# A GAT and message-passing network over 50,000 nodes: running sums stored to DRAM, and part of layer 2's weighting given to ScalarE

**Trace summary.** One profiled execution on the slowest core, in us unless ns is written; L12 is line 12 of the kernel. 1 busy time (PEld: TensorE's weight loads), 2 busy tenths in 40 slices (PEclk: granted clock), 3 DMA queues, 4 the chain that ended last, 5 costly groups with the idle time before them and its releaser, 6 DMA issues. The chain is left out here.

```text
span 3374.6 us, 58534 instructions
## 1 busy us (share of the span) xinstructions
PE 2673.2 (79%) x18015; PEld 2326.7 (69%) x18015; DVE 2581.3 (76%) x7197; ACT 1578.4 (47%) x3357; POOL 1555.1 (46%) x1490
## 2 busy tenths in 40 slices
PE   6667665355860002999999989999999999999999
PEld 2556554354430002999999979999999999999998
DVE  8555556887997785666666648888888898888887
ACT  1544543354432222444444435555555555555554
POOL 3555554730777735332332214444444444444443
PEclk7877888689985555999999989999999999999999
DMA  3666663464953442222222213333233333323332
GB/s 71 235 212 224 228 211 93 122 185 148 121 61 113 153 146 87 73 80 76 76 87 78 76 66 93 92 93 96 93 91 91 91 93 96 92 91 91 95 94 65
DMA packets 304796, 378.05 MB, mean 112 GB/s; under 512 B 100598, under 2 KB 242138, under 8 KB 303398
## 3 DMA queue, kind: packets, MB, share of 16 engines
q1 hardware_dynamic: 230870, 250.81, 24.1%
q0 software_dynamic: 73808, 125.88, 14.5%
HBM read 314.89 MB, written 194.32 MB: 151 GB/s over the span
## 5 line engine op out<-in xcount | busy, mean ns | idle before, releaser
L1789 POOL DMA_INDIRECT u_gb<-GS,u_idx x391 | 393.4, 1006 | 776.3 <-ACT u_gb L1879 709.6
L1926 PE MATMUL u_U_ps<-low,u_hT_hi 128*128 128x512 f32 x1564 | 428.9, 396 | 0.0
L1947 PE MATMUL u_O_ps<-low,u_uT_hi 128*128 128x256 f32 x3128 | 428.7, 279 | 0.0
L1510 POOL DMA_INDIRECT m_xin<-Xfull,m_idx x196 | 199.8, 1019 | 422.1 <-ACT m_xn L1631 358.8
L1947 PEld LDWEIGHTS u_O_ps<-low,u_uT_hi 128*128 128x128 f32 x3128 | 393.2, 188 | 0.0
L1899 ACT ACTIVATE u_xn<-u_xt,u_nmr,u_rstd 128x256 f32<-128x256 f32 x391 | 214.1, 595 | 333.9 <-DVE u_nmr L1829 331.6
L1926 PEld LDWEIGHTS u_U_ps<-low,u_hT_hi 128*128 128x128 f32 x1564 | 294.5, 188 | 72.0
L1847 DVE SCALAR_TENSOR_TENSOR u_uT_lo<-u_uT_ps,u_uT_hi 128x512 fp32r<-128x512 f32 x391 | 251.9, 686 | 88.5 <-ACT u_uT_hi L1905 84.9
L1905 ACT ACTIVATE u_uT_hi<-u_uT_ps 128x512 fp32r<-128x512 f32 x391 | 212.4, 595 | 153.8 <-PE u_uT_ps L1937 148.4
L1879 ACT ACTIVATE u_gb<-ub1r 128x512 f32<-128x512 f32 x391 | 225.5, 624 | 95.1 <-DVE u_ua L1859 84.8
L1926 PE MATMUL u_U_ps<-low,u_hT_lo 128*128 128x512 f32 x782 | 263.8, 418 | 2.5 <-DVE u_hT_lo L1841 2.5
(11 more groups left out here) (371 smaller groups left out, 7099.9 us busy)
## 6 DMA issues: line engine op xcount, KB each, us to landing
Xfull<-in_x SPq DMA_DIRECT2D x20, 2500.0 KB, 11.0
u_xt<-Xfull SPq DMA_DIRECT2D x195, 256.0 KB
out_dram<-u_ot SPq DMA_DIRECT2D x195, 256.0 KB, 2.8
GS<-m_gs SPq DMA_DIRECT2D x49, 512.0 KB, 4.4
F<-b_high SPq DMA_DIRECT2D x49, 260.0 KB, 3.6
b_fring<-by_dst SPq DMA_DIRECT2D x49, 256.0 KB, 3.3
H<-b_h SPq DMA_DIRECT2D x49, 256.0 KB, 2.0
b_fring<-H SPq DMA_DIRECT2D x49, 256.0 KB, 2.7
```

The costliest lines, as they stand in the source:

```text
L1510: pool.indirect_dma_start(out=xin[:, s, j, q, :], out_offset=None, in_=Xfull, in_offset=bass.IndirectOffsetOnAxis(ap=idx[:, s, j, q:q + 1] ...
L1789: pool.indirect_dma_start(out=gb[:, s, j, :], out_offset=None, in_=GS, in_offset=bass.IndirectOffsetOnAxis(ap=idx[:, s, j:j + 1], axis=0), ...
L1926: mm = pe.matmul(U_ps[j][:, :], hT[h_part][:, k, j * P:(j + 1) * P], uw1[w_part][:, k, :], start=((w_part, h_part) == PARTS[0] and k == 0) ...
L1947: mm = pe.matmul(O_ps[:, j * D:(j + 1) * D], uT[u_part][:, j, m, :], uw2[w_part][:, m, :], start=((w_part, u_part) == PARTS[0] and m == 0) ...
```

**Old kernel.**

| what | value |
|---|---|
| median of 3 runs | 3375.14 us (3368.45 to 3392.01) |
| the profiled execution | 3376.35 us, span 3374.6 us |
| layer 1, weighting of the first to the last pair | 606.8 to 801.7 us |
| layer 2, running sum of the first to the last pair | about 1016 to 1285.7 us |
| 720 to 800 us (layer 1): busy DVE, PE, ACT | 74.81, 43.32, 47.06 us of 80; 195 GB/s at a DMA share of 0.64 |
| 1044 to 1133 us (layer 2): busy DVE, POOL | 67.60, 70.41 us of 89; 132 GB/s at 0.43 |
| 1180 to 1284 us (layer 2): busy DVE, POOL | 86.20, 42.69 us of 104; 152 GB/s at 0.47 |
| DVE weighing of one 128x256 tile, layer 2 | 418 ns |

**Reference program.**

```python
def gat_conv(h, src, dst, W, al, ar, residual):
    feat = (h @ W).reshape(N, H, D)                     # H = 4 heads of D = 64
    el, er = jnp.sum(feat * al, axis=-1), jnp.sum(feat * ar, axis=-1)
    e = jax.nn.leaky_relu(el[src] + er[dst], NEG_SLOPE)
    ex = jnp.exp(e - jax.ops.segment_max(e, dst, num_segments=N)[dst])
    a = ex / jax.ops.segment_sum(ex, dst, num_segments=N)[dst]
    msg = feat[src] * a[:, :, None]
    rst = jax.ops.segment_sum(msg, dst, num_segments=N)
    if residual:
        rst = rst + h.reshape(N, H, D)
    return jax.nn.elu(rst).reshape(N, H * D)

h = jnp.maximum(_layernorm(x), 0.0)
x = x + gat_conv(gat_conv(h, ..., residual=False), ..., residual=True)
...   # then the message network and the update over all 50,000 nodes
```

**Patch.**

`cap` and its two additions per pair are gone, in both layers. Instead the queue stores every pair of running sums to a new DRAM table (`R1`, `R2`; 256 KB per pair), and at the end POOL gathers from it the one row per partition that is needed, into `rgot`. A slot of `acc` is reused after three pairs, so `add_even` now waits for the store of the pair three before. In layer 2 DVE weighs only the even tile of a pair; ACT weighs the odd one with four activations of 128x64, one for each head, and `add_odd` waits for it.

```diff
...
     H1 = dram("H1", [EDGES, D], F32)
+    R1 = dram("R1", [EDGES, D], F32)
+    R2 = dram("R2", [EDGES, D], F32)
     F2 = dram("F2", [EDGES + 1, FROW], F32)
...
             acc = t_("acc", [P, 3, 2, D])
-            cap = t_("cap", [P, D])
             ex = t_("ex", [P, 2, 2, D])
...
             rfix = t_("rfix", [P, D])
+            rgot = t_("rgot", [P, 2, D])
             hfix = t_("hfix", [P, D])
...
             (w_in, w_hi, w_lo) = ([sm(f"{n}{s}") for s in range(2)] for n in ("w_in", "w_hi", "w_lo"))
+            rgot_zero, rgot_in = sm("rgot_zero"), sm("rgot_in")
+            a_ready, odd_made = sm("a_ready"), sm("odd_made")
+            r_out = [sm(f"r_out{s}") for s in range(3)]
+            q_out = [sm(f"q_out{s}") for s in range(3)]
             r2_ready, f2_even, mw1e_in, mw1e_hi, hi_made, lo_made, fix_low = (sm(n) for n in (
...
             h1_rows = H1.rearrange("(p t) w -> p t w", t=TILES)
+            r_rows = R1.rearrange("(p t) w -> p t w", t=TILES)
+            q_rows = R2.rearrange("(p t) w -> p t w", t=TILES)
             f2_rows = F2[0:EDGES, :].rearrange("(p t) w -> p t w", t=TILES)
...
+                    def store_r(G_):
+                        sp.wait_ge(acc_made, G_ + 1)
+                        sp.dma_start(r_rows[:, 2 * G_:2 * G_ + 2, :], acc[:, G_ % 3, :, :]).then_inc(r_out[G_ % 3], 16)
+
+                    def store_q(G_):
+                        sp.wait_ge(acc2_made, G_ + 1)
+                        sp.dma_start(q_rows[:, 2 * G_:2 * G_ + 2, :], acc[:, G_ % 3, :, :]).then_inc(q_out[G_ % 3], 16)
+
                     def store_f2(G_):
...
-                    staged(PAIRS, (store_f2, 12), (store_h, 6), (load_f, 0))
+                    staged(PAIRS, (store_f2, 12), (store_h, 6), (store_r, 4), (load_f, 0))
...
-                    for G_ in range(PAIRS):
+                    for G_ in range(PAIRS + 2):
+                        if G_ >= 2:
+                            store_q(G_ - 2)
+                        if G_ >= PAIRS:
+                            continue
                         load_hx(G_)
...
+                    def fetch_sums(table, out_of, k):
+                        if k == 0:
+                            pool.wait_ge(rgot_zero, 1)
+                        for s in range(3):
+                            pool.wait_ge(out_of[s], 16 * len(range(s, PAIRS, 3)))
+                        pool.sem_inc(apart, 1)
+                        pool.indirect_dma_start(out=rgot[:, k, :], out_offset=None, in_=table,
+                                                in_offset=bass.IndirectOffsetOnAxis(ap=edge_i[:, 0:1], axis=0),
+                                                bounds_check=EDGES - 1, oob_is_err=False).then_inc(rgot_in, 16)
+
+                    fetch_sums(R1, r_out, 0)
                     pool.wait_ge(hfix_made, 1)
...
                         t += 1
+                    fetch_sums(R2, q_out, 1)
                     pool.wait_ge(xf_made, 1)
...
                     dve.memset(acc[:, :, :, :], 0.0)
-                    dve.memset(cap[:, :], 0.0)
+                    dve.memset(rgot[:, :, :], 0.0).then_inc(rgot_zero, 1)
                     dve.memset(mw1e_full[:, :], 0.0).then_inc(mw1e_zero, 1)
...
-                    def weigh(G_, source, gate, made):
+                    def weigh(G_, source, gate, made, tiles=2):
                         gate()
-                        for j in range(2):
+                        for j in range(tiles):
                             f_of = source(2 * G_ + j)
...
-                    def add_even(G_):
+                    def add_even(G_, out_of):
                         t, a = 2 * G_, G_ % 3
+                        if G_ >= 3:
+                            dve.wait_ge(out_of[a], 16 * (G_ // 3))
                         dve.scalar_tensor_tensor(acc[:, a, 0, :], acc[:, (G_ - 1) % 3, 1, :], cont[:, t:t + 1], val[:, G_ % 2, 0, :],
                                                  ALU.mult, ALU.add)
-                        dve.scalar_tensor_tensor(cap[:, :], val[:, G_ % 2, 0, :], headf[:, t:t + 1], cap[:, :], ALU.mult, ALU.add)
...
                         t, a = 2 * G_ + 1, G_ % 3
-                        dve.scalar_tensor_tensor(cap[:, :], val[:, G_ % 2, 1, :], headf[:, t:t + 1], cap[:, :], ALU.mult, ALU.add)
+                        if made is acc2_made:
+                            dve.wait_ge(odd_made, G_ + 1)
                         dve.scalar_tensor_tensor(acc[:, a, 1, :], acc[:, a, 0, :], cont[:, t:t + 1], val[:, G_ % 2, 1, :],
                                                  ALU.mult, ALU.add).then_inc(made, 1)
-
-                    headf = firstf
...
                         if 1 <= T <= PAIRS:
-                            add_even(T - 1)
+                            add_even(T - 1, r_out)
                         if 3 <= T < PAIRS + 3:
...
                     dve.wait_ge(c_made, 1)
-                    dve.tensor_tensor(rfix[:, :], C_ps[:, 0:D], cap[:, :], ALU.add).then_inc(rfix_made, 1)
+                    dve.wait_ge(rgot_in, 16)
+                    dve.tensor_tensor(rfix[:, :], C_ps[:, 0:D], rgot[:, 0, :], ALU.add).then_inc(rfix_made, 1)
                     dve.wait_ge(efix_made, 1)
...
                     dve.tensor_copy(mb[:, :, :], over_heads(ohe))
-                    dve.memset(cap[:, :], 0.0)
-                    dve.memset(acc[:, 2, 1, :], 0.0)
                     dve.drain()
...
                     softmax(2)
+                    dve.drain().then_inc(a_ready, 1)
                     dve.wait_ge(mw1e_hi, 1)
...
                         if T < PAIRS:
-                            weigh(T, lambda t: feat(t)[:, 0:D], lambda: None, val2_made)
+                            weigh(T, lambda t: feat(t)[:, 0:D], lambda: None, val2_made, tiles=1)
                         if 1 <= T <= PAIRS:
-                            add_even(T - 1)
+                            add_even(T - 1, q_out)
                         if 3 <= T < PAIRS + 3:
...
                     dve.wait_ge(c2_made, 1)
-                    dve.tensor_tensor(rfix[:, :], C_ps[:, 0:D], cap[:, :], ALU.add)
+                    dve.wait_ge(rgot_in, 32)
+                    dve.tensor_tensor(rfix[:, :], C_ps[:, 0:D], rgot[:, 1, :], ALU.add)
                     dve.drain()
...
+                    def weigh_odd(G_):
+                        if G_ == 0:
+                            act.wait_ge(a_ready, 1)
+                        else:
+                            act.wait_ge(acc2_made, G_ - 1)
+                        t = 2 * G_ + 1
+                        for h in range(HEADS):
+                            last = act.activation(val[:, G_ % 2, 1, h * D_HEAD:(h + 1) * D_HEAD], feat(t)[:, h * D_HEAD:(h + 1) * D_HEAD],
+                                                  ACT.Copy, scale=a4[:, h, t:t + 1])
+                        last.then_inc(odd_made, 1)
+
                     def high_weights(n):
...
+                    weigh_odd(0)
                     for T in range(PAIRS):
+                        if T + 1 < PAIRS:
+                            weigh_odd(T + 1)
                         exp_r2(T)
...
```

**Estimate beforehand.** Layer 1 was taken as bound by a ring, layer 2 by POOL's scatters, then DVE from about pair 25. Terms -11 - 27 + 6 + 2 = -30 us gave 3345 us, 8 times in 10 between 3326 and 3365.

**After the run.** New time over old: 0.9849, so faster.

The changed kernel took 3327.2 us (median of 4 runs, 3324.25 to 3330.09) beside 3376.09 us for the kernel before: a ratio of 0.9849, 95% interval 0.9813 to 0.9886, or about 49 us less. Measured again beside other runs it took 3339.5 us, ratio 0.9887 (0.9871 to 0.9904), or 39 us less. The forecast was 3345 us, 30 us less, with 0.38 on faster by over 1% and 0.58 on a change within 1%.

What follows compares the result with a forecast made beforehand.

Steps and rivals of the forecast that it cites:

- the ring: Layer 1: DVE low part, PE and ACT high part tie pairs; 3.89 us a turn, 0.29 us slack, about 0.25 us returned.
- the term of "about 11" us: Layer 1: 49 x 0.25 is 12 us, about 11 us gained with lower-clock pairs and a faster first fill.
- a loss of 1: Layer 1: earlier pairs at a lower clock and a faster first fill take the gain from 12 us to about 11.
- GpSimd set the pace up to about pair 25: Layer 2, first half: four POOL scatters, 5.7 us a pair, set the pace; DVE's relief can't shorten them.
- VectorE behind it, worth 27 us: Layer 2 from about pair 25: DVE sets the pace; about 1.15 us a pair goes, 27 us over 24 pairs.
- ACT had the room: Layer 2: ACT has room for the four small activations that take over one weighing per pair.
- The gather behind the last scatter: Layer 2's end: gather waits for POOL's last node scatter; it, its landing and the mending chain stand alone, about 6 us.
- The 2 us taken off for fuller queues: Both layers: running-sum stores add 256 KB a pair, nearly filling layer 1's queues at 282 GB/s; 2 us of gain lost.
- The rival: Both layers: stores saturate transfers, so loads and reuse of running sums arrive late; the kernel ends near 3385 us.

**Why the forecast had the gain too small.**

**The main cause.** The kernel became 49 us faster in the first comparison (39 in a second), over 1% in both where the forecast had put 0.58 on a change within 1%. The cause is that two capture additions per pair left VectorE's stream in both layers, and one weighting per pair in layer 2: layer 1's weighting fell from 194.9 to 168.2 us, and layer 2's from pair 24 on from 140.2 to 115.3 us. With layer 2 changed alone the kernel took 3351.8 us, some 26 us below the kernel before (ratio 0.9924; by its interval 17 to 34 us), and layer 1 gave the rest, 13 to 23 us in time by the medians.

**Layer 1: the ring was right, its sum was not.** The forecast said that a pair is tied to the next by a ring (low part on DVE, turning and product on PE, high part on ACT), so that of 0.8 us spared only some 0.25 us a pair come back. The changed kernel's turns, counted from one pair's turning on PE to the next's, take 3.65 us against 3.89, and the kernel before has the same 3.65 in its last turns, when no pair is left to weigh. With one addition of 0.4 us put back a turn stayed at 3.65 us in nearly all of the layer, while DVE's wait for ACT fell from 31.7 us to 12.0. The step that failed is the term of "about 11" us for the layer: 12 for the closed turns, with the first fill and the pairs at the lower clock put together at a loss of 1. The traces show 26.7, in three parts, read off the turns. The fourth turn, before and after:

```profile
632.09 1.09 PE L1364 MATMUL b_rank<-ident,b_h 128*128 128x128 f32 x4 [2.74 <-DVE low L1091]
```

```profile
624.74 1.09 PE L1411 MATMUL b_rank<-ident,b_h 128*128 128x128 f32 x4 [1.94 <-DVE low L1123]
```

The filling of the ring, from the first weighting (606.8 and 604.8 us) to the fourth turn, went from 25.3 us to 19.9: 5.4 us. With one addition put back it took 22.6, halfway, so there DVE's relief counts in full; all three profiles with both additions have 25.3, and all four with none have 19.9. The tighter turns gave 12.9 us, near the 12 of the forecast, a little more because, in the old layer 1 with the clock held (by three transposes per pair on PE that nothing reads), the turns up to about 726 us were 4.03 us long and not 3.90. (The 0.13 us are one copy of 128x8 on DVE, 0.30 us there and 0.16 later; what lengthens it was not found.) And 8.4 us were the clock: from the fourth turn to the last weighting it took 169.6 us before, 161.2 with the clock held at full speed, and 148.3 in the changed kernel. What the forecast put at a loss of 1 us was a gain of 5.4 + 8.4 = 13.8 us between these two profiles.

**The clock: a cost that was taken as fixed.** The forecast took the pairs at TensorE's lower clock as pairs that can't gain. In the trace before, the clock fell six times between 640 and 726 us to the lower of its two levels (1.2 and 2.4 GHz), each time in a turn ahead of which PE had waited 1.85 to 2.04 us for DVE's low part, and the turns that it hit took 4.2 to 5.3 us. One such fall came at 690.7 us, between these two starts, which lie 4.40 us apart:

```profile
689.68 0.63 PE L1364 MATMUL b_rank<-ident,b_h 128*128 128x128 f32 x4 [2.04 <-DVE low L1091]
...
694.08 1.09 PE L1364 MATMUL b_rank<-ident,b_h 128*128 128x128 f32 x4 [1.56 <-DVE low L1091]
```

In the changed kernel PE waits 1.56 us a turn and the granted clock stays at 1.00 from the fifth turn on (from the sixth in its second profile). With the transposes added to the old layer 1 the clock stayed at 1.00 too, and the weighting took 186.6 us in place of 194.9. But this part isn't steady: the same old layer 1 took 189.3 us in another run, and those transposes made the kernel only 2 us faster in time (ratio 0.9993, 0.9982 to 1.0003). So the clock explains some 3 to 8 us of a trace (189.3 and 194.9 against 186.6), and not most of the gain. The Trainium skill, "TensorE: Matmul & The Clock Gate", section "A second HAM failure mode: psum-queue depth-cycling", tells of a kernel whose short idle stretches between groups of matmuls make the clock swing between its two levels. The trace before agrees: it swings with waits of at most 2.04 us.

**Layer 2: right where it was placed.** The forecast had GpSimd set the pace up to about pair 25, and VectorE behind it, worth 27 us; 24.9 us came from there and 1.7 from the last steps. With the captures put back those pairs took 132.5 us against 115.4, with both weightings on DVE 123.0, so the captures, exchanged for the stores, are worth 17 us net, and ACT's help about 7. From the carry's product, PE's matmul that ends layer 1's sums, to pair 24 eight profiles show 309.4 to 316.6 us, with captures or without and with either engine weighting: there DVE's wait for scatters took up what it was spared, 50.0 us after against 26.0 before. The three with captures took 311.4 to 316.6 us and the five without 309.4 to 314.0, so a few us of gain there are not ruled out.

**ACT had the room.** An activation of 128x64 took 332 ns and four of them 1.05 us a pair; no wait of DVE for them shows in the profile. The Trainium skill, "ScalarE: Activation LUTs", section "What ACT_TABLE_LOAD costs", gives 186 ns and 0.833 ns per element, 93 ns more for a scale read from a tile, and an overlap of 93 ns between neighbours: an estimate of 332 ns and of 1.05 us by that page, and the trace agrees.

**The end, and the traffic.** The gather behind the last scatter was forecast at 6 us and cost 6.9. The 2 us taken off for fuller queues did not show: from 720 to 750 us of layer 1 the transfers ran at 290 GB/s at a share of 0.93, and the turns kept to 3.65 us. The rival, that the stores would make loads and slots late, did not come about: in both layers no wait of DVE for a load or for a slot's store shows in the profile.

**What stays open.** The changed kernel's two medians differ by 12 us, its two gains by 10. Between its two profiles 5.9 us lie ahead of layer 1 and 4.6 us in GpSimd's half of layer 2, both untouched by the change in what sets their pace, and 1.8 us in layer 1's weighting; what makes them vary wasn't tried. A part of the 19 us by which the first gain exceeds the forecast may therefore be no property of the change. The second result, 3339.5 us, is 6 us from the forecast, but that is luck and no merit of the sum: in its profile the weighting of layer 1 again took 24.9 us less than before, not 11, and the slower stretches ahead of it and in layer 2 hid this.

**What to carry to other kernels.**

When work leaves an engine inside a ring of engines, sum three parts apart: the fill and the start, where no ring is closed and the whole relief counts, the closed turns, where only the slack counts, and turns that run slow for another reason, which the relief may mend. Read the slack from turns in every part of the stage, not from one window. And before ten microseconds are explained, measure the changed kernel in two comparisons: stretches that an edit doesn't touch can move that far.

**What was not expected of the hardware.**

- In the kernel before, TensorE's granted clock fell in layer 1 although PE never waited more than 2.04 us between its fourth turn and 730 us; later in the same layer it held at 1.00 with 1.82 us of wait a turn. What tells the stretches apart was not tested. In the two profiles of that layer without added work all nine falls between its sixth turn and 730 us came in turns with a wait of 1.85 to 2.04 us ahead of them.
- The transfers ran at 296 and 308 GB/s at shares of 0.95 and 0.96 in two windows of layer 1, and over both layers a 256 KB store of sums still landed in 2.3 us (median), without a wait on DVE for a slot.
